# A decoder block on eight cores: rope tables loaded by head rows, setup biases in column tiles, a new order, and 16 products ahead of the first transposes

### What does this kernel compute?

```python
x = x + self_attention(layernorm(x))            # 16 heads, rope on q and k, biases
x = x + cross_attention(layernorm(x), ctx)      # 16 heads, 77 keys, biases
x = x + graph(layernorm(x))                     # below

# graph: 6 nodes; each takes q, k, v from earlier nodes through edge matrices We
q = ew[c,0] * (nodes[in_q] @ We[eq] + be[eq]);  k = ...;  v = ...
nodes[c] = act_w[c] * mha(q, k, v, Wq[c], Wk[c], Wv[c], Wo[c]) + q   # 8 heads
out = layernorm(nodes[5], ln_g, ln_b)
```

### What was edited?

1. The cosine, sine and `rotate` tables and the query and key biases are no longer loaded with `LW0` and `LW3` and permuted by `PM` and `PK`. A new ACT step, `LT0`, issues ten DMAs that read the rows in head order, straight into place. Readers of tables or permuted biases (`QI`, `KI`, `QC`, `KC`, `QH` of the cross stage, `SG`) wait for all ten.
2. `SR` is gone. `RB` takes the bias column itself, repeated 32 times, as the stationary operand, in four column tiles. `BT` and `NB` are written in column tiles too.
3. The constants of slot 1 and those derived from the identity move out of the part that all engines wait for, into a DVE step `CL0`.
4. `TR0.0@1+16` puts 16 products of the identity with itself (128 columns each) in front of the wait for `LNN0.0`.
5. The whole `ORDER` is new.

```diff
-LOAD_COPIES = [5, 3, 2, 3, 2, 2, 3]
+LOAD_COPIES = [2, 3, 2, 3, 2, 2, 3]
+HEAD_COPIES = 10
-CONSTS = 4 + 3 * SLOTS + 6
+CONSTS = 4 + 3
+LATE_CONSTS = 8
...
-LOADX0 LNS0.0 LW0 LW2 LW3 LNP0.0 LNN0.0 TR0.0@2 WP0 TRE0.0 V0.0@2 SR0 LW1 LOADC0 LOADC1 SG0 PM0@0 RB0@6 RE0 XB0.0 PK0
-Q0.0@1 QB0.0 LOADX1 K0.0@6 QI0.0 QX0.0 LU1 LU3 WP1 QC0.0 KI0.0 QS0.0 K0.1@7 VE0.0 QA0.0 KX0.0 KC0.0 PM1@4 PK1 LNS1.0
-KI0.1 K1.1@3 KI1.1 KS0.0 SR1 WS1 LU0 KA0.0 LU2 KH0.0 LNP1.0 LNN1.0 XB1.0 RB1@5 RE1 WS3 TR1.0@0 LU5 TRE1.0 S0.0.0@42
+LOADX0 LW0 LW2 LT0 LW3 LNS0.0 CL0 LNP0.0 WP0 LNN0.0 SG0 TR0.0@1+16 RB0@6 TRE0.0 Q0.0@1 RE0 XB0.0 QB0.0 K0.0@2 QI0.0 LOADX1
+LW1 QX0.0 QC0.0 QS0.0 KI0.0 LU0 RB1@7 LOADC1 QA0.0 V0.0@5 LU1 WP1 LOADC0 KC0.0 LU3 LU2 KX0.0 WS0 K1.1@0 KS0.0 VE0.0 WS1
+K0.1@1 KA0.0 LNS1.0 KH0.0 LU5 LW6 RE1 LNP1.0 KI0.1 S0.0.0@42 KI1.1 LU4 LNN1.0 SM0.0.0 MX0.0.0.0 TR1.0@7 TRE1.0 S0.0.1@02
...
+LNS2.1 ST3.0.2@62 EX3.0.1.1 FC1 LNP2.1 PV3.0.1 EX3.0.2.0 FN1.1 LNN2.1 EX3.0.2.1 ST3.0.3@46 FN1.0 CM3.0.0 STORE1.0
+PV3.0.2@0 STORE1.1 EX3.0.3.0 CG3.0.0 LOADC3 TR2.1@2 EX3.0.3.1 RC3.0.0 PV3.0.3 XB3.0 NR3.0.0 K3.1@1 CM3.0.1 KH2.1 XB2.1
+CG3.0.1 OB3.0.0@7 TRE2.1 Q2.1@5 RC3.0.1 QB2.1 KI3.1 NR3.0.1 QH2.1.1 KH3.1 OB3.0.1 QH2.1.0 S2.1.0@04 XA3.0 V2.1@6 LNS3.1
...
-EX3.7.0.1 NR2.7.1 MR3.7.1 OB2.7.1 ST3.7.1@06 PA3.7.0.0 PV3.7.0@4 EX3.7.1.0 EX3.7.1.1 PA3.7.0.1 FA2 PS3.7.0 LNS2.7 FC2
-LNP2.7 PA3.7.1.0 PA3.7.1.1 RC3.7.0 FN2.1 STORE2.1 PV3.7.1@7 PS3.7.1 FN2.0 OA3.7@1 RC3.7.1 NR3.7.0 OB3.7.0 NR3.7.1
-OB3.7.1 FA3 LNS3.7 STORE2.0 FC3 LNP3.7 FN3.1 STORE3.1 FN3.0 STORE3.0
...
+PV3.7.1@0 FA2 PS3.7.1 NR3.7.0 OA3.7@4 RC3.7.1 NR3.7.1 OB3.7.0 LNS2.7 OB3.7.1 FC2 LNP2.7 FA3 LNS3.7 FN2.1 LNP3.7 FN2.0
+STORE2.1 FC3 STORE2.0 FN3.1 FN3.0 STORE3.1 STORE3.0
...
+        def of_heads(t, rows):
+            half = P // 2
+            return [(t[half * x:half * (x + 1)], rows[half * x:half * (x + 1)].rearrange("(r c) n -> c r n", c=4))
+                    for x in range(2)]
...
-            [(w_qkv[:, :, :], by_rows(wqkv_t)), (b_qkv[:, :, :], bqkv), (dealt_tables[:, 2 * T:], rotate),
-             (dealt_tables[:, 0:T], cosine), (dealt_tables[:, T:2 * T], sine)],
+            [(w_qkv[:, :, :], by_rows(wqkv_t)), (b_v[:, :], bqkv[:, 2, :])],
...
+        by_head_loads = [
+            pair for t, rows in ((b_qk[:, :, :].rearrange("p i k -> p (i k)"), bias_rows(bqkv)),
+                                 (tables[:, 0:T], cosine), (turn[:, :], rotate), (tables[:, T:2 * T], sine),
+                                 (b_xqk[:, :, :].rearrange("p i k -> p (i k)"), bias_rows(bx)))
+            for pair in of_heads(t, rows)]
...
+            if k == "LT":
+                for dst, source in by_head_loads:
+                    act.dma_start(dst, source).then_inc(sem["by_heads_loaded"], 16)
...
+            if k == "CL":
+                done(dve.memset(v_half[1][:, :, :, :], 1.0), "late_consts", (a, 0))
+                done(dve.memset(neg_max[1][:, :, :, :], 0.0), "late_consts", (a, 1))
+                done(dve.memset(cross_k[1][:, :, :], 0.0), "late_consts", (a, 2))
...
-            elif k == "SR":
...
-                    last = matmul(bank_of(a)[:, 0:D], spread_b[:, c, :], w[:, c, :], c == 0, c == KC - 1)
+                    for r in range(0, P, ROWS):
+                        last = matmul(bank_of(a)[r:r + ROWS, 0:D], bias[:, c:c + 1].to_broadcast([P, ROWS]), w[:, c, :],
+                                      c == 0, c == KC - 1, skip_group_check=True)
```

More of the change, by code:

```diff
@@ L232 @@
[L232 to L246, removed]
```

372 lines of the change are left out of this document (181 added, 191 removed).

### Where does the old version spend its time?

How to read it: one execution, slowest core, us unless ns; L and a number is a source line. 1 busy time by engine, 2 the same in 40 slices (tenths; PEclk the granted TensorE clock), 3 DMA queues, 4 the chain that set the end, 5 groups by cost and what they waited for, 6 DMA issues and landing times.

```text
span 634.7 us, 22758 instructions; the slowest of 8 cores (630.3 to 634.7 us)
## 1 busy us (share of the span) xinstructions
PE 588.5 (93%) x9918; PEld 343.6 (54%) x9918; DVE 413.2 (65%) x751; ACT 392.1 (62%) x692; POOL 122.3 (19%) x251
## 2 busy tenths in 40 slices
...
GB/s 188 111 181 138 158 124 42 2 3 2 2 2 3 3 2 2 2 3 3 3 35 11 11 1 2 2 2 2 3 3 2 3 2 2 3 3 3 2 2 35
DMA packets 10177, 17.47 MB, mean 28 GB/s; under 512 B 2528, under 2 KB 5856, under 8 KB 9952
## 3 DMA queue, kind: packets, MB, share of 16 engines
...
...
HBM read 14.97 MB, written 1.05 MB: 25 GB/s over the span
## 4 chain that ended last, share of the span: by engine, by line
PE 78%; DVE 11%; ACT 4%; issue 3%; POOL 2%; DMA 1%; SPq 0%; DVEq 0%; POOLq 0%; ACTq 0%
PE banks L1230 41%; PE banks L1224 36%; DVE neg_max L1142 4%; ACT probs L928 2%; DMA dealt_tables<-in_sine 1%; PE banks L1373 1%; DVE neg_max L1140 1%; DVE context_t L1172 1%; POOL v_full L784 1%; POOL neg_max L793 1%; ACT late_scores L961 0%; DVE context_t L1170 0%; DVE n_tok L1101 0%; DVE stats L1088 0%; DVE stats L1086 0%
## 5 line engine op out<-in xcount | busy, mean ns | idle before, releaser
L928 ACT ACTIVATE probs<-banks 128x1024 f32<-128x1024 f32 (+1 forms) x160 | 145.1, 937 | 53.7 <-PE banks L1224 50.4
L793 POOL TENSOR_TENSOR neg_max<-neg_max 128x8 f32<-128x8 f32 (+1 forms) x144 | 36.0, 250 | 383.8 <-DVE neg_max L1142 331.5
L1142 DVE TENSOR_REDUCE neg_max<-banks 128x4 f32<-128x1024 f32 x64 | 78.2, 1222 | 35.4 <-PE banks L1224 35.0
L1224 PE MATMUL banks<-q_heads,k_heads 32*128 32x256 f32 (+1 forms) x1152 | 85.6, 406 | 5.9 <-DVE context_t L1154 1.4
L961 ACT ACTIVATE late_scores<-banks 128x1024 f32<-128x1024 f32 x64 | 65.6, 1025 | 37.0 <-PE banks L1224 34.4
L1224 PE MATMUL banks<-k_heads,q_heads 32*128 32x256 f32 (+1 forms) x1152 | 80.4, 393 | 5.4 <-ACT probs L928 1.5
L1142 DVE TENSOR_REDUCE neg_max<-late_scores 128x4 f32<-128x1024 f32 x64 | 77.6, 1212 | 1.2 <-ACT late_scores L961 1.2
L1224 PEld LDWEIGHTS banks<-q_heads,k_heads 32*128 32x128 f32 (+1 forms) x1152 | 51.6, 181 | 36.5 <-issue 24.7
L1224 PEld LDWEIGHTS banks<-k_heads,q_heads 32*128 32x128 f32 x1152 | 52.2, 186 | 32.1 <-issue 20.2
L1181 DVE TENSOR_TENSOR n_tok<-probs 128x512 f32<-128x512 f32 x48 | 34.1, 711 | 35.2 <-PE banks L1224 22.8
L1181 DVE TENSOR_TENSOR pair_sums<-probs 128x512 f32<-128x512 f32 x48 | 34.5, 720 | 27.3 <-ACT probs L928 27.0
...
## 6 DMA issues: line engine op xcount, KB each, us to landing
...
out_y<-x_tok SPq DMA_DIRECT2D x8, 128.0 KB, 1.8
...
```

What stands on the lines that cost most here:

```text
L793: done(pool.tensor_tensor(max_columns(s, j, g, n), max_columns(s, j, g, n - 1), upper_columns(s, j, g, n - 1), ALU.subtract), "max_split", ...
L928: done(act.activation(probs_of(b, j, g, p)[0:rows, :, 0:kt, :] .rearrange("p c k t -> p c (k t)"), psum[0:rows, b0:b0 + 2, 0:kt * T], ACT. ...
L1142: last = dve.reduce_max(maxima, scores.rearrange("p c (q t) -> p c q t", q=QT), AX_X, negate=True)
L1224: return nc.tensor.matmul(bank_ap, lhs, rhs, start=start, stop=stop, **kw)
```

### What were the times without the change?

| | |
|---|---|
| median of 2 runs | 637.02 us (636.54 to 637.5) |
| the profiled execution | 636.54 us |
| its span, slowest core (core 5) | 634.7 us |
| spans of all cores | 630.3 to 634.7 us |
| PE busy | 588.5 us, 93% of the span |
| DVE, ACT, POOL busy | 413.2, 392.1, 122.3 us |
| chain that ended last | PE 78%, DVE 11%, ACT 4%, issue 3%, POOL 2%, DMA 1% |

### What was predicted before the run?

PE was taken as the bound, busy 588.5 of 634.7 us. Against the profiled 636.5, -4.5 + 0.8 + 1.5 - 1.2 + 0.3 + 1.0 = -2.1 gave 634.4; with 0.5 for the median, 635.0 us, range 628.5 to 640.5.

### What happened to the run time?

Run time went down by 1.6%.

The changed kernel takes **626.67 us** (median of 11 runs, 624.68 to 646.91) against 638.88 us for the kernel before in the same comparison (10 runs). The ratio is 0.9839, 95% interval 0.9806 to 0.9872: 1.6% or about 10 us faster, less than the 2% that would be told as faster.

A forecast was written before the change was run, and what follows sets the result against it.

The forecast's parts named there:

- What a cold stretch is worth: PE at 1.2 GHz: half of such time is lost work, 4.4 us of 8.9, matching the cores' 4.2 us span difference.
- The 16 products: Ahead of the first transposes: end between 6.6 and 10.7 us, cost 0, and Q, QB and K run at full speed behind.
- The tables: LT0's ten issues on ACT take 0.43 us each; the tenth is issued by 6.5 to 7 and lands at T = 13.5.
- the rival of late tables: At the start: the tenth copy lands at 17.4, S0.0.0 starts at 30.5, total 639 us; chance 0.20.
- From T to S0.0.0: From the tenth table copy's landing (T) to first scores: 13.1 us, bound by unit loads behind LOADX1, 3.0 later than rope.
- the setup: Everything before the first scores: S0.0.0 starts at 26.6 instead of 31.09, -4.5 us, between 24 and 30.5.
- What is owed then: At S0.0.0: TR1.0 now stands behind it, +0.8 us; PE arrives cold, +1.5 us, bounds 0 and 2.
- Column tiles: After the start: narrow NB and BT products, with RB2, take work off PE, about -1.2 us in all.
- LOADC3: Context load now behind STORE1.0 and STORE1.1 on SP, with K3.1 on PE waiting: +0.3 us, at most +3.
- The remaining order, 0 ± 3: All other reordering of steps: 0, plus or minus 3 us, since PE idles 11.3 us in one stage.
- second sign of being wrong: Prediction is wrong if idle and cold time from 320 to 430 us changes by more than 3 us.
- the middle, 627, at 0.05: Rival, attention of samples 2 and 3: no clock fall at 402 us, half of 17 us returns, 627 us; chance 0.05.

The follow-up runs named there:

- plain_on_sp: Changed kernel with its ten head-order copies replaced by five plain ones, rows laid in head order on the host, issued by SP: median 642.05 us.
- late_units: Changed kernel with unit scalings, their loads, and context keys with their copies moved behind S0.0.0: 637.32 us, ratio 0.9860 to the kernel before.

### Why was the prediction right or wrong, step by step?

- *What a cold stretch is worth.* Wrong, and confirmed by luck. Of the 4.2 us between the spans of cores 5 and 0, 1.9 lay ahead of S0.0.0 (31.09 against 29.23); behind it 2.4 us stand against 7.1 us more at 1.2 GHz, that is 0.3 per us and not a half.
- *Constants, LNN0.0.* Right: 2.48, and LNN0.0 ends at 10.18, between 9.0 and 10.6.
- *The 16 products.* Their length was right (6.6 us, 2.63 to 9.24) and nothing waited for them. Full speed for Q behind them was wrong: Q ran at 1.2 GHz at 17.97, because PE idled in between.
- *The tables.* **The first step that failed.** I took 0.43 us for an issue from plain copies on SP; these took 0.55 to 3.84, ended at 14.9 instead of 7, and the tenth landed at 19.9 in the median and 22.6 in core 4, not at 13.5. Even the rival of late tables was set too early (17.4). The landing behind the issue was judged well: in plain_on_sp, where the issues end at 6.0 in the median, SG0 starts at 13.5 and S0.0.0 at 26.6, just the values that were forecast. And I priced what the landing holds up but not the issues themselves: TRE0.0 stood behind them on ACT, a step of the moved work's own engine.
- *From T to S0.0.0.* Right: 13.1 predicted, 13.2 in the median (12.1 to 15.0 over the cores), 13.1 to 13.9 in the medians of four kernels. Units and contexts together were later than rope by 2.0 us (late_units), where the prediction had 3.0 for the units; I had overlooked that the contexts of K1.1 and K0.1 stand there on PE too, at nearly the same time.
- *So the setup* gave +3.9 instead of -4.5. S0.0.0, 31.7 to 37.2, was outside of 24 to 30.5.
- *What is owed then.* The cold start of S0.0.0 was right: from there to 60 us 2.4 us are lost to the clock instead of 1.2, +1.2 for +1.5. The +0.8 for TR1.0 can't be told apart.
- *Column tiles.* -1.2 was too small as work (-2.3: the narrow products of one column take 0.43 us, not 0.74) and too large as time in the old order, where it all became waiting.
- *LOADC3.* Right at about 0: it was issued at 375.34 and K3.1 ran at 377.89 with no wait. *Tail:* +0.6 for +1.0.
- *The remaining order, 0 ± 3.* **The step that decided.** It is worth 14 us. I read PE's idle time of 46 us as a whole and priced two places of the sequence; I didn't ask how much of the idle time behind the start (25 us in the mean) a sequence could remove. It removed a third of it, and most of the fall of the clock near 402: from 320 to 430 us idle and cold time came to 22.6 us before and 15.8 after, 6.2 of the difference being clock. That is more than the 3 us that the prediction named as its second sign of being wrong. I had named this (the middle, 627, at 0.05), but with "all cores showed the fall" against it: eight cores that run one sequence are one observation of it.

The forecast came as near as it did because two errors of 8 and 14 us had opposite signs; that is luck.
